# D x of four scan directions added in the first one, and y of the second direction begun by its own first product

## What was changed

One diagonal of D, summed over all four directions, takes the place of two, and is used in the first direction alone. Tiles of the second direction get no products of x with D. Their bank is begun by the first product of states with C in it (`start=True` for the first bank and the first half of the states), and `y_started` is given right behind those four products.

```diff
-        "d_diag": sb("d_diag", [DW, 2, DB, DW]),
+        "d_diag": sb("d_diag", [DW, DB, DW]),
...
-            nc.vector.tensor_tensor(Dsum[:, :, :], Ds[:, 0:2, :], Ds[:, 2:4, :], ALU.add).then_inc(d_summed, 1)
+            nc.vector.tensor_tensor(Dsum[:, 0:2, :], Ds[:, 0:2, :], Ds[:, 2:4, :], ALU.add).then_inc(d_summed, 1)
             dve.wait_ge(d_summed, 1)
-            for o in range(2):
-                for db in range(DB):
-                    nc.vector.tensor_scalar(keep["d_diag"][:, o, db, :], keep["ident"][0:DW, 0:DW], Dsum[:, o, db:db + 1],
-                                            None, ALU.mult)
+            nc.vector.tensor_tensor(Dsum[:, 2, :], Dsum[:, 0, :], Dsum[:, 1, :], ALU.add).then_inc(d_summed, 1)
+            dve.wait_ge(d_summed, 2)
+            for db in range(DB):
+                nc.vector.tensor_scalar(keep["d_diag"][:, db, :], keep["ident"][0:DW, 0:DW], Dsum[:, 2, db:db + 1],
+                                        None, ALU.mult)
...
+            def starts(step):
+
+                return step < NSEG or backwards(step)
+
             def start_y(X):
 
                 step, db = divmod(X, DB)
                 need(pe, y_out, X)
+                if not starts(step):
+                    return
                 if backwards(step):
...
-                                                x2[0:DW, X % DT_RING, 4 * b + m:SEG:TB], keep["d_diag"][:, direction(step), db, :],
+                                                x2[0:DW, X % DT_RING, 4 * b + m:SEG:TB], keep["d_diag"][:, db, :],
                                                 start=(b == 0), stop=True, skip_group_check=True)
                 last.then_inc(y_started, 1)
...
                         last = nc.tensor.matmul(ybank[m * TB:(m + 1) * TB, b * DW:(b + 1) * DW], D[:, g, b * 4 + m, ni, :],
                                                 hT[:, n % HT_RING, m * 128 + ni * DW:m * 128 + (ni + 1) * DW],
-                                                start=False, stop=True, skip_group_check=True)
+                                                start=not starts(step) and g == 0 and b == 0 and ni == 0, stop=True,
+                                                skip_group_check=True)
+                    if not starts(step) and g == 0 and b == 0 and ni == 0:
+                        last.then_inc(y_started, 1)
                 last.then_inc(y_mm, 1)
```

More of the change, by code:

```diff
@@ L105, in phase1 @@
         Ds = sb("p1_Ds", [DW, NK, DB])
-        Dsum = sb("p1_Dsum", [DW, 2, DB])
+        Dsum = sb("p1_Dsum", [DW, 3, DB])
         by_rows = sb("p1_by_rows", [HALF, CT, L])
```

## The program it belongs to

```python
x0 = xc.reshape(b, d, L)                                   # rows
x1 = xc.transpose(0, 1, 3, 2).reshape(b, d, L)             # columns
xs = jnp.stack([x0, x1, x0[..., ::-1], x1[..., ::-1]], axis=1)
...
def step(hs, inp):
    xt, dt, Bt, Ct = inp
    dA = jnp.exp(dt[..., None] * As)
    hs = hs * dA + (dt * xt)[..., None] * Bt[:, :, None, :]
    y = jnp.einsum('bkdn,bkn->bkd', hs, Ct)
    return (hs, y)
...
ys = ys + xs * Ds.reshape(K, d)[None, :, :, None]
y0 = ys[:, 0] + ys[:, 2, :, ::-1]
y1 = ys[:, 1] + ys[:, 3, :, ::-1]
y = y0 + y1.reshape(b, d, w, h).transpose(0, 1, 3, 2).reshape(b, d, L)
```

## Where the time went without the edit

| | us |
|---|---|
| median of 3 runs (1391.78 to 1393.27) | 1392.54 |
| the profiled execution's own time | 1390.19 |
| its span on the slowest core, core 7 (all cores 1374.2 to 1388.4) | 1388.4 |
| TensorE matmul busy | 1006.6 (73%) |
| VectorE busy | 1117.4 (80%) |
| ScalarE busy | 957.1 (69%) |
| GpSimd busy | 1045.9 (75%) |
| stretch 436 to 680 us: VectorE, GpSimd busy | 213.74, 215.22 of 244 |
| the same stretch: granted TensorE clock | 0.94 |

### Its profile

The page is one execution under the profiler, slowest core; times in us unless marked ns, Lnnn a source line. Parts: engine busy times, 40 slices in busy tenths (PEclk is TensorE's granted clock), DMA queues, the critical chain, the costliest instruction groups (busy, mean ns, idle before and its releaser), DMA issues. The chain is left out here.

```text
span 1388.4 us, 40931 instructions; the slowest of 8 cores (1374.2 to 1388.4 us)
## 1 busy us (share of the span) xinstructions
PE 1006.6 (73%) x17694; PEld 759.3 (55%) x17694; DVE 1117.4 (80%) x993; ACT 957.1 (69%) x1375; POOL 1045.9 (75%) x372
## 2 busy tenths in 40 slices
PE   4984027787878878787788777697777778564676
PEld 2331026675767766676666666575665656322364
DVE  3880059999999999999899999999899999225677
ACT  2447028797878888797788879788888889332124
POOL 0000059999999999999999999999999999024204
PEclk9998558999999999999989999999999999865766
DMA  3129986655556565746666585657647650580001
GB/s 70 45 61 294 266 179 142 148 119 140 127 115 152 123 152 117 165 116 139 121 143 156 140 157 141 163 137 158 154 112 155 147 125 14 109 151 0 1 1 46
DMA packets 140698, 173.51 MB, mean 125 GB/s; under 512 B 98694, under 2 KB 108646, under 8 KB 139238
## 3 DMA queue, kind: packets, MB, share of 16 engines
q1 hardware_dynamic: 139654, 160.41, 51.3%
q10 hardware_dynamic: 864, 10.49, 2.4%
HBM read 135.71 MB, written 35.13 MB: 123 GB/s over the span
## 5 line engine op out<-in xcount | busy, mean ns | idle before, releaser
L679 POOL TENSOR_TENSOR u<-dtx,reps 128x2048 f32<-128x2048 f32 x192 | 875.9, 4587 | 11.5 <-DMA reps<-rows 11.1
L727 DVE TENSOR_TENSOR_SCAN arena<-dA,state,u 128x1024 f32<-128x1024 f32 x288 | 656.7, 2331 | 35.5 <-POOL u L679 28.7
L803 PE MATMUL pT<-ident,arena 128*128 128x128 f32 x3072 | 480.4, 304 | 139.6 <-DVE arena L727 65.4
L752 ACT ACTIVATE dA<-dt,Aneg 128x1024 f32<-128x1024 f32 x384 | 431.8, 1125 | 167.5 <-DVE arena L727 139.0
L803 PEld LDWEIGHTS pT<-ident,arena 128*128 128x128 f32 x3072 | 403.8, 197 | 203.0 <-ACT hT L758 99.9
L758 ACT ACTIVATE hT<-pT 128x512 f32<-128x512 f32 x768 | 418.1, 595 | 45.4 <-PE pT L803 44.4
L816 PE MATMUL ybank<-hT,arena 128*32 128x64 f32 x12288 | 282.3, 229 | 121.4 <-ACT hT L758 93.7
L816 PEld LDWEIGHTS ybank<-hT,arena 128*32 128x32 f32 x12288 | 204.5, 114 | 190.0 <-ACT hT L758 128.2
L727 DVE TENSOR_TENSOR_SCAN arena<-dA,u 128x1024 f32<-128x1024 f32 x96 | 213.6, 2271 | 63.6 <-POOL u L679 59.1
L668 POOL TENSOR_TENSOR dtx<-dt,x 128x1024 f32<-128x1024 f32 x48 | 114.4, 2383 | 173.1 <-DMA x<-xs 173.1
L709 DVE TENSOR_TENSOR arena<-pmask,ccol 128x512 f32<-128x512 f32 x128 | 80.7, 671 | 0.8 <-PE ybank L816 0.8
(11 more groups left out here) (137 smaller groups left out, 593.8 us busy)
## 6 DMA issues: line engine op xcount, KB each, us to landing
reps<-rows SPq DMA_DIRECT2D x256, 256.0 KB, 7.7
dt<-dts SPq DMA_DIRECT2D x96, 256.0 KB, 4.8
x<-xs SPq DMA_DIRECT2D x96, 256.0 KB, 4.6
ytok<-yout SPq DMA_DIRECT2D x192, 64.0 KB, 3.4
dts<-arena ACTq DMA_DIRECT2D x4, 2048.0 KB, 28.2
yprev<-ytok SPq DMA_DIRECT2D x96, 64.0 KB, 3.6
xs<-p_by_rows SPq DMA_DIRECT2D x8, 384.0 KB, 3.0
xs<-arena SPq DMA_DIRECT2D x2, 1536.0 KB, 12.7
```

The source lines that it names most:

```text
L679: nc.gpsimd.tensor_tensor(u[:, P % UP, :, :], dtx2[:, X % 2, :].unsqueeze(1).broadcast_to([128, 2, SEG]), reps[:, rep_slot(step, j), :, :] ...
L727: nc.vector.tensor_tensor_scan(h[:, G % HQ, np, turn], dA[:, U % 2, turn], u[:, U // 2 % UP, U % 2, turn], state[:, col:col + 1] if step % ...
L752: nc.scalar.activation(dA[:, U % 2, :], dt2[:, X % DT_RING, :], ACT.Exp, scale=keep["Aneg"][:, col:col + 1]).then_inc(exp_done, 1)
L803: last = nc.tensor.transpose(pT[:, n % 2, m * 128:(m + 1) * 128], quad[:, 4 * b + m:NP * SEG:TB], keep["ident"][:, :])
```

## Forecast, written ahead of the run

GpSimd, without idle time in the second direction, was taken to set the pace. From 1392.54 us, 0 for TensorE's removed work and 0.3 for the setup were subtracted, giving 1392.2 us, between 1389.2 and 1395.0.

## On the chip

About level: a run takes 0.32% less time than it did.

The changed kernel took 1391.19 us (median of 19 runs, 1387.53 to 1393.11), the kernel before, run in turn with it, 1395.05 us (19 runs, 1389.71 to 1401.85). The ratio is 0.9968, with a 95% interval from 0.9955 to 0.9982: 0.3% faster, about 4 us. Before this comparison three runs of the kernel before had given 1392.54 us; in the longer series its slowest run lies 12 us above its fastest, while the changed kernel stays within 6 us.

A forecast was written before the change was run, and what follows sets the result against it.

The forecast's parts named there:

- GpSimd paces the scan: Second direction, 436 to 680 us: GpSimd's products take 218.9 and 28.4 us, with 0.0 us idle before either, all untouched.
- The worth on the path is 0 us: Second direction of the scan: removing some 19 us of TensorE's D x products shortens the kernel by 0 us.
- gets idle time, not an earlier end: Second direction: TensorE still waits for hidden states and their transposes, so the removed 19 us become idle time.
- rival of 1373 us: Fast case: TensorE's 19 us in the second direction lie on the path; faster by over 0.2% had chance 0.12.
- The new setup on VectorE, at most 0.5 us: Setup at 20 us: three of six 240 ns multiplications go, one small addition comes; at most 0.5 us gained.
- The signal that y is started, which frees a buffer of x, comes no later in effect: Tile begin, second direction: the signal comes at about 518.6 us against 518.74 before, the same.
- the slower kernel of 1413 us: Slow case: signal 1.7 us late in twelve tiles, GpSimd passing on all, +20 us; slower by over 0.2% had 0.09.

The follow-up runs named there:

- the small filler: Changed kernel with 32 small products of x with one diagonal column put into each of 36 tiles; 1402.63 us, ratio 1.0063 to the kernel before.
- the large filler: Changed kernel with two large products of the identity with x put into each of 36 tiles; 1392.36 us, ratio 0.9982 to the kernel before.

## Afterwards

### Why the prediction was right in its time and wrong in the size of the change

**Main cause of the measured outcome.** The kernel became 0.3% faster because TensorE has 1536 instructions fewer to fetch in the second of the four scan directions, where its stream is densest (18.5 matmul records per us before, against 17.4 in the first direction and 15.6 in the third). TensorE's instructions arrive in packets of 256, and where the next packet is late, TensorE stops at the border of two packets without waiting for any engine. In the kernel before, TensorE's idle time without a releaser, nearly all of it such stops, is 9.6 us of the second direction on the mean core in one trace and 19.2 us in another, with 7.63 us at once; in the changed kernel it is 2.9 us. All 699 stops of 1 us or more in the eight traces lie at such a border and end 0.74 to 1.79 us after the end of an instruction packet. The longest pass through ScalarE and VectorE to GpSimd, which paces the scan and has no slack. That the number of instructions counts and not TensorE's time, two kernels show that put work back into 36 tiles of the changed kernel: with 144 large products, 31.5 us of TensorE's busy time in the scan, the time was 1392.36 us; with 2304 small records, 51.5 us, it was 1402.63 us; and the kernel before, less busy than the one with the large products (773.6 and 776.8 us against 790.2), took 1395.43 us beside them.

**GpSimd paces the scan: right.** Its products take 218.9 us before and 218.3 us after in the second direction, and the scan's length is 1004 to 1009 us on any core on which GpSimd doesn't wait for VectorE.

**"The worth on the path is 0 us": this is the step that failed.** The prediction argued it from GpSimd's idle time of 0.0 us, which was that of one core in one execution at the lower end of the kernel's range. With the same kernel traced again, GpSimd waited 9.8 us for VectorE on the slowest core and 3.4 us on the mean core, and the scan was 1018.8 us long there instead of 1007. The term was mis-sized: about 4 us instead of 0. The trace at hand had a sign of it that the prediction didn't use. Among its waits in the second direction (what waited, for what, us in total, times, longest) is

```profile
PE ybank L816 <- issue: 12.4, 7, 2.8
```

which is 12.4 us in seven pieces, in the rows of small products, with nothing to wait for. In the long execution the slowest core was the one with the most of GpSimd's waiting for VectorE, but that isn't always so: with the 2304 small records put back, the slowest core had 7.9 us of it and another one 21.6 us, as the cores' times lie up to 14 us apart (1374.2 to 1388.4 us) even where GpSimd hardly waits for VectorE.

**TensorE "gets idle time, not an earlier end": right for its busy time, wrong for its instructions.** The two kernels with work put back show the difference. A price in busy microseconds (the 19 us of the removed products, of which the prediction made its rival of 1373 us, with all of it on the path) sees neither the 6 instruction packets nor what a late one costs. The 19 us are 12 tiles of 1.59 us; the prediction gave for them 768 records of about 248 ns, which would be 190 us, as the records of a tile overlap: 64 of them take 1.59 us.

**The new setup on VectorE, at most 0.5 us: held, within what can be measured.** With the new setup alone and all D x products in place the kernel took 1396.80 us against 1396.38, ratio 1.0006 (0.9988 to 1.0023).

**The signal that y is started, which frees a buffer of x, comes no later in effect: held.** It comes 1.9 us after the copy-out instead of 1.6. The forecast had 518.6 against 518.74 us. The prediction let it free the load two tiles ahead; the kernel has three buffers of x, so it is the load three tiles ahead. GpSimd doesn't wait for x in that stretch before or after, so the slower kernel of 1413 us, in which the late signal would have held GpSimd up in each of twelve tiles, didn't come about.

**The time and the chances.** Forecast were 1392.2 us and, with a chance of 0.79, a change within 0.2%. The time came out as 1391.19 us, but that it lies so near is in part luck: it is measured against 1395.05 us for the kernel before and not the 1392.54 us of three runs that the sum started from, so the forecast change was 0.3 us and the measured one 3.9 us. Faster by over 0.2% had got 0.12. The measured ratio of 0.9968 (0.9955 to 0.9982) is small, and the kernel before against itself gave 1.0018. That the gain is real rests on the set, with ratios of 0.9968, 0.9975 and 0.9960 for the three kernels without the products of the second direction, and 1.0018 and 1.0006 for the two with them; the last four share one series of the kernel before.

### What to carry to other kernels

Count TensorE's instructions, not only its busy time. Where many small products follow each other (64 matmul records in 1.6 us here), look for idle time of cause "issue" inside such a row, and price a removal in instruction packets too: the same filling of 36 tiles cost 18 packets as small products and 1 as large ones. An idle time of zero on the pacing engine holds for the execution that was profiled: look at all cores and at the spread of the times before saying that work elsewhere is worth nothing, because on eight cores the slowest one counts.

### What the runs showed of the hardware that was not expected

TensorE's instructions come in packets of 256 instructions and 16.4 KB (1536 instructions fewer, 6 packets fewer; 18 more with the small filler of 2304 matmuls and as many weight loads, 4608/256). Where a packet comes late TensorE stands still at its border, for up to 7.63 us, with no releaser in the trace: there the packet started 4.7 us after TensorE had stopped and took 1.35 us, and TensorE went on 1.55 us after its end.

The Trainium skill, page "Runtime: NRT & Kernel Launch", section "Instruction fetch mechanics", says that each engine's instruction memory is refilled in blocks of 16 KiB, 256 instructions, through a queue of its own: the traces agree with that size. It goes on: "The cost of crossing a 16 KiB boundary is one DMA tail-bump, mostly hidden." By number the traces agree: on core 7 of the kernel before, second trace, 108 of 128 crossings in the scan are passed without a stop of 1 us. But the rest isn't small for TensorE here, and the measurement decides: 19.2 us of stops on the mean core in 250 us, and 10.3 us of the kernel's time between the two fillers.

A small product is no shorter for having less to do: the 64 records of a tile took about 1.6 us with 64 columns (1.59 us) and 54.4/36 = 1.5 us with one column.

Stops and a lower clock go together. Around the stop of 7.63 us the granted clock of that core was 1.00 (2.4 GHz) from 640 to 649.9 us, while TensorE was busy for 8.33 us of 9.9; it was 0.67 on the mean of the 7.6 us in which TensorE stood still, and 0.50 (1.2 GHz) from 658.5 to 660.5 us, where the eight records of transposes took 1.97 us. At 1.00, in the first trace of the kernel before, they took 1.16 us. In the second direction, on the mean core, the granted clock was 0.95 in the changed kernel and with the large filler, 0.92 in the second trace of the kernel before and 0.90 with the small filler.
